# A graph network kernel on one Trainium2 core: the owner matrix made by an integer subtraction and one unsigned comparison, and the second norm's statistics moved one VectorE place back

## The chip, the cores and the metric

The kernel runs on one core of a Trainium2 chip. The metric is device time in microseconds of one execution. Five engines work at the same time, each through its own list of instructions, and wait for each other by semaphores: PE (TensorE, with its weight loads PEld), DVE (VectorE), ACT (ScalarE), POOL (GpSimd) and SP (SyncE, which here only issues DMAs).

## The reference

There are B = 128 graphs of N = 128 nodes with F = 64 features; the hidden width is H = 192.

```python
# layer 0
h = jnp.maximum(_layernorm(x, axis=-1), 0.0)
mask = (adj > 0.0).astype(x.dtype)
W1a, W1b = (W1[:F], W1[F:])
xj_proj = h @ W1a
diff = h[:, :, None, :] - h[:, None, :, :]
e = jax.nn.relu(xj_proj[:, :, None, :] + diff @ W1b + b1)
hm = jnp.einsum('bjkh,bjk->bjh', e, mask)
x = x + hm @ W2 + jnp.sum(mask, axis=-1)[..., None] * b2
# layer 1
h = jnp.maximum(_layernorm(x, axis=-1), 0.0)
x = x + jnp.einsum('bnm,bmf->bnf', adj, h) @ W.T
```

The costly part is the first layer: for every node j the sum over its neighbours k of relu(P[j] + Q[k]), where P = h(W1a + W1b) + b1 and Q = -h W1b, each 192 wide.

## The kernel before, in words

**Edges.** A node has on average some 16 neighbours. The prologue turns the adjacency matrix into codes, a running count along each row, so that "the n-th neighbour of node j" can be found by one comparison. The first 16 neighbours of every node are taken in four chunks of four slots each. For slot s of chunk i, VectorE compares the codes with a constant and gets a one-hot matrix (`hot`, line 790, four graphs at a time); TensorE multiplies it with Q (`gather`, line 400) and adds into a PSUM slot that ScalarE has filled with P (`seed`, line 561). VectorE then takes relu and adds into `acc` (`consume`, line 804: 128 x 384, two slots at a time, two banks for each chunk). The slots form a ring of three in PSUM. The first sums of a graph start from `start`, which GpSimd makes (line 900).

**Owned rows.** Neighbours beyond the 16th go in rows: each node that has any owns as many rows as it needs, three edges to a row, at most 128 rows in a graph. The owner matrix of a graph says which: its element [j, r] is 1 where first_row[j] <= r < end_row[j]. `count_h` holds 0 to 127 along the free dimension in f16. Before, line 838 makes `from_first`, 1 where r >= first_row[j], and line 841 makes `owner`, r < end_row[j] times `from_first`. Both are made one graph ahead, line 838 in chunk 0 of a step and line 841 in chunk 1. TensorE uses `owner` to fetch the codes of the rows (line 442), to transpose it (line 445) and to seed the fifth chunk (line 428). The tables `first_row` and `end_row` are written once in the prologue (lines 783 and 784), from `owned`, the number of rows of each node.

**Second norm.** Graphs are handled in pairs from here. `out_ps` brings the first layer's result of two graphs, and VectorE adds it to x (line 857, chunk 3 of an odd step, signalled as `x1_ready`). In chunk 4 of the same step it takes `bn_stats` of the two graphs (line 861, signalled as `stats2_ready`), and in chunk 0 of the next, even step, behind the first sums, `bn_aggr` (line 826, signalled as `mv_ready`). GpSimd makes the factor and the shift from these (lines 924 to 932), ScalarE normalises (line 618), TensorE aggregates with the adjacency matrix (line 500) and multiplies with W (line 468), and VectorE adds the result to x (line 868, chunk 4 of an even step); SP stores it.

**Order.** The order of each engine's instructions is written out by hand in `step(b, u)`, one step for each graph and engine, with u = b modulo 12, and software-pipelined: step b on VectorE consumes graph b, prepares the one-hot matrices of the next four graphs, the owner matrix of graph b + 1 and the second norm of graphs b - 4 and b - 3. An engine handles its own list in order; a wait holds all that is behind it.

Of the kernel before, what the change touches and what calls it, by code (L numbers as in the profile page):

```python
# [28 lines left out]
F16 = mybir.dt.float16  # L29
I32 = mybir.dt.int32  # L30
ALU = mybir.AluOpType
# [22 lines left out]
def gnn_kernel(nc, x, adjT, W1a, W1b, b1, W2, b2, W3T, CONSTS, out):  # L54


    N, B, F = x.shape
# [12 lines left out]
    with ExitStack() as ctx:  # L70
        def sb(name, shape, dt=F32):
            return ctx.enter_context(nc.sbuf_tensor(name, shape, dt))
# [5 lines left out]
        x_all = sb("x_all", [N, B, F])  # L78
# [18 lines left out]
        count_h = sb("count_h", [N, N], F16)  # L97
# [8 lines left out]
        any_loops = sb("any_loops", [1, 1], I32)  # L106
        loops = sb("loops", [1, 2, B], I32)
        first_row = sb("first_row", [N, B])
        end_row = sb("end_row", [N, B])
        first_code = sb("first_code", [N, B], F16)  # L110
        spare = sb("spare", [N, B])
        h1 = sb("h1", [N, 2, F])
# [19 lines left out]
        owned = scratch[:, 15 * B:16 * B]  # L132
# [4 lines left out]
        coder = scratch[:, 21 * B:22 * B].bitcast(F16)[:, 0:N]  # L137
        mom = sb("mom", [N, 4, B])
        onehot_row = sb("onehot_row", [N, SLOTS, N], F16)
        from_first = sb("from_first", [N, N], F16)  # L140
        owner = sb("owner", [N, 2, N], F16)
        ownerT = sb("ownerT", [N, QUAD, N])
        code_row = sb("code_row", [N, N], F16)
# [12 lines left out]
        stats2 = sb("stats2", [N, 2, 6])  # L156
        mv = sb("mv", [N, 2, 2, 2])
# [15 lines left out]
        tables = bank[-1].rearrange("p (k b) -> p k b", b=B)  # L173
# [45 lines left out]
        from_ready = sem("from_ready")  # L219
# [64 lines left out]
        def exists(b):  # L284
            return not isinstance(b, int) or 0 <= b < B

        def place(u, i):

            return (CHUNKS * u + i) % RING
# [17 lines left out]
        def pairs(b, u, t, d):  # L307

            return (b + d) // 2 + 1 if isinstance(b, int) else t * (BODY // 2) + (u + d) // 2 + 1
# [9 lines left out]
        def wait_apart(eng, semaphore, value):  # L319


            if not isinstance(value, int):
                eng.reg_mov(until[eng.engine], value)
                eng.wait_ge(weights_ready, 1)
                value = until[eng.engine]
            eng.wait_ge(semaphore, value)
# [330 lines left out]
        def _(dve):  # L657
# [122 lines left out]
            nc.vector.tensor_scalar(loops[0:1, 1, :], fits[0:1, :], -float(LOOPED), float(LOOPED), ALU.mult, ALU.add)  # L780
            dve.wait_ge(owned_sums, 1)
            nc.vector.tensor_scalar(loops[0:1, 0, :], tables[0:1, 3, :], float(LOOPED), None, ALU.mult)
            nc.vector.tensor_copy(end_row[:, :], tables[:, 2, :])
            chain(nc.vector.tensor_tensor(first_row[:, :], tables[:, 2, :], owned, ALU.subtract))
            nc.vector.tensor_scalar(first_code[:, :], first_row[:, :], 2.0 * ROW_SLOTS, None, ALU.mult).then_inc(tables_ready, 1)
            dve.wait_ge(tables_ready, 1)
# [14 lines left out]
            def consume(u, to, bank_, first):  # L801

                sums = acc[u % QUAD]
                return nc.vector.scalar_tensor_tensor(sums, slots[to][:, bank_], 0.0, start[:, :, :] if first else sums, ALU.max,  # L804
                                                      ALU.subtract if first else ALU.add)

            def step(b, u, looped=False, t=None):
                main = exists(b)
                at = bass.ds(b + 1, 1)
                for i in range(CHUNKS):  # L810
                    if i == 3 and main and exists(b + 1):
                        dve.wait_ge(p_ready, b + 2)
                        second_part(b + 1, u + 1)
                    if main and i < REGULAR:
                        if i == 0:
                            dve.wait_ge(start_ready, b + 1)
                            if exists(b - 4):
                                dve.wait_ge(transposed, transposes(b - 2))
                        else:
                            dve.wait_ge(summed, b * REGULAR + i)  # L820
                        dve.wait_ge(gathered, b * GATHERS + i * BANKS + 1)
                        consume(u, place(u, i), 0, i == 0).then_inc(half_summed, 1)
                    if i == 0 and u % 2 == 0 and exists(b - 4):
                        wait_apart(dve, stats2_ready, pairs(b, u, t, -4))
                        for g in range(2):
                            last = nc.vector.bn_aggr(mv[:, (u - 4) // 2 % 2, g, :], stats2[:, g, :])
                        last.then_inc(mv_ready, 1)
                    if i < REGULAR:
                        prepare(b, u, i)
                    if main and i < REGULAR:  # L830
                        dve.wait_ge(half_summed, b * REGULAR + i + 1)
                        dve.wait_ge(gathered, b * GATHERS + i * BANKS + 2)
                        consume(u, place(u, i), 1, False).then_inc(summed, 1)
                    if i == 0 and exists(b + 1):

                        if main:
                            dve.wait_ge(owner_ready, b + 1)
                        nc.vector.tensor_scalar(from_first[:, :], count_h[:, :], first_row[:, at], None, ALU.is_ge).then_inc(from_ready, 1)
                    if i == 1 and exists(b + 1):
                        dve.wait_ge(from_ready, b + 2)  # L840
                        nc.vector.scalar_tensor_tensor(owner[:, (u + 1) % 2, :], count_h[:, :], end_row[:, at], from_first[:, :], ALU.is_lt,
                                                       ALU.mult).then_inc(owner_ready, 1)
                    if i == 2 and main:

                        dve.wait_ge(rows_ready, b + 1)
                        for s in range(ROW_SLOTS):
                            last = nc.vector.tensor_scalar(onehot_row[:, s, :], code_row[:, :], 2.0 * (COVERED + s) + 1.0, None,  # L847
                                                           ALU.is_equal)
                        last.then_inc(onehot_row_ready, 1)
                    if i == 3 and u % 2 and exists(b - 3):  # L850

                        dve.wait_ge(xb_ready, pairs(b, u, t, -3))
                        dve.wait_ge(mixed, mixes(b))
                        if exists(b + 1):
                            dve.wait_ge(p_ready, b + 2)
                        pair = bass.ds(b - 3, 2)
                        nc.vector.tensor_tensor(x_all[:, pair, :], x_all[:, pair, :], out_ps, ALU.add).then_inc(x1_ready, 1)
                    if i == 4 and u % 2 and exists(b - 3):
                        wait_apart(dve, x1_ready, pairs(b, u, t, -3))
                        for g in range(2):  # L860
                            last = nc.vector.bn_stats(stats2[:, g, :], x_all[:, b - 3 + g, :])
                        last.then_inc(stats2_ready, 1)
                    if i == 4 and u % 2 == 0 and exists(b - 8):
                        dve.wait_ge(mixed, mixes(b))
                        if exists(b + 1):
                            dve.wait_ge(p_ready, b + 2)
                        pair = bass.ds(b - 8, 2)
                        nc.vector.tensor_tensor(x_all[:, pair, :], x_all[:, pair, :], out_ps, ALU.add).then_inc(y_ready, 1)
# [137 lines left out]
```

## Time and profile before

| | before |
|---|---|
| median of 3 runs | 861.12 us (858.23 to 863.24) |
| the profiled execution, device time | 863.18 us |
| its span, first to last instruction | 861.1 us |
| VectorE busy | 831.3 us (97%), 2908 instructions |
| TensorE busy | 820.6 us (95%) |
| ScalarE busy | 798.5 us (93%) |
| GpSimd busy | 632.8 us (73%) |
| mean granted TensorE clock | 0.978 |

Busy is the time in which an engine had at least one instruction under way. Matmuls are pipelined and their ends are modelled, so that TensorE's busy share says less than the others'. The prologue takes the first 60 us or so, and after 835 us the pipeline drains; the stretch between repeats itself every two graphs.

### The profile page before, as it was taken

To read this page: it belongs to the slowest core of one execution; us is meant where nothing else is said; L and a number is where in the kernel's file an instruction comes from. 1 tells how busy PE (TensorE), PEld (TensorE's weight loads), DVE (VectorE), ACT (ScalarE), POOL (GpSimd) and SP (SyncE) were. 2 spreads that over 40 slices of the span, in tenths; PEclk is the share of its full clock that TensorE was granted. 3 is DMA by queue.
4 is the path that set the end of the run, shared out by engine and by line. 5 is a ranking of instruction groups with operands and counts; after the bars stand their busy time and mean duration, and the time that the engine had idled before them with its cause. 6 is when DMAs were issued, how large, how long until landed. Compare 5 with 4: busy or idle time off the path is not lost.

```text
span 861.1 us, 26682 instructions
## 1 busy us (share of the span) xinstructions
PE 820.6 (95%) x8242; PEld 707.9 (82%) x8243; DVE 831.3 (97%) x2908; ACT 798.5 (93%) x2241; POOL 632.8 (73%) x1164
## 2 busy tenths in 40 slices
PE   3779999999999999999999999999999999999996
PEld 1447888888888888888888888888888888888895
DVE  6989999999999999999999999999999999999993
ACT  4769999999999999999999999999999999999993
POOL 0855777777777877877787778877877777778772
PEclk9779999999999999999999999999999999999996
DMA  9800000000000000000000000000000000000000
GB/s 339 312 1 2 2 14 21 21 14 21 20 20 9 20 21 20 14 21 21 21 8 21 19 21 14 21 20 21 11 18 21 21 17 17 21 20 9 26 2 22
DMA packets 26705, 27.54 MB, mean 32 GB/s; under 512 B 3521, under 2 KB 24513, under 8 KB 25537
## 3 DMA queue, kind: packets, MB, share of 16 engines
q1 hardware_dynamic: 25488, 25.37, 8.7%
q8 instruction: 68, 1.11, 0.5%
q14 instruction: 77, 0.62, 0.2%
q10 hardware_dynamic: 1072, 0.43, 0.2%
HBM read 21.59 MB, written 4.19 MB: 30 GB/s over the span
## 4 chain that ended last, share of the span: by engine, by line
PE 73%; DVE 16%; ACT 4%; issue 4%; DMA 1%; POOL 1%; SPq 0%; ACTq 0%; POOLq 0%; DVEq 0%
PE ring L400 40%; DVE acc L804 11%; PE ring L428 6%; PE prep L457 4%; PE prep L465 3%; PE post L500 3%; PE post L494 3%; PE post L487 2%; PE post L488 2%; PE prep L463 2%; PE prep L468 1%; ACT ring L561 1%; DVE onehot_row L847 1%; DVE onehot_space L790 1%; DMA x_all<-x_nbf_dram 1%
## 5 line engine op out<-in xcount | busy, mean ns | idle before, releaser
L804 DVE SCALAR_TENSOR_TENSOR acc<-ring,acc 128x384 f32<-128x384 f32 x896 | 489.6, 546 | 0.6
L561 ACT COPY ring<-P 128x384 f32<-128x384 f32 x1024 | 463.5, 501 | 28.4 <-DVE acc L804 22.4
L400 PE MATMUL ring<-PQ,onehot_space 128*128 128x192 f16 x4096 | 427.0, 247 | 7.7 <-ACT ring L561 4.1
L400 PEld LDWEIGHTS ring<-PQ,onehot_space 128*128 128x128 f16 x4096 | 322.2, 99 | 60.3 <-issue 15.2
L914 POOL TENSOR_TENSOR row_space<-row_space 128x192 f32<-128x192 f32 x256 | 155.6, 608 | 83.2 <-ACT row_space L599 71.5
L900 POOL TENSOR_SCALAR start<-P,spare 128x192 f32<-128x192 f32 x128 | 136.0, 1063 | 69.7 <-ACT P L611 68.9
L790 DVE TENSOR_SCALAR onehot_space<-mask_all 128x512 f16<-128x512 f16 x512 | 151.8, 299 | 0.0
L428 PE MATMUL ring<-PQ,owner 128*128 128x384 f16 (+1 forms) x512 | 93.9, 306 | 0.0
L400 PE MATMUL ring<-PQ,onehot_row 128*128 128x192 f16 x768 | 84.3, 246 | 0.9 <-DVE onehot_row L847 0.8
L599 ACT ACTIVATE row_space<-ring 128x576 f32<-128x576 f32 x128 | 82.5, 645 | 0.7 <-PE ring L400 0.7
L939 POOL TENSOR_TENSOR PQ<-P,PQ 128x192 f16<-128x192 f32 x128 | 73.8, 576 | 2.7 <-ACT P L611 2.7
L400 PEld LDWEIGHTS ring<-PQ,onehot_row 128*128 128x128 f16 x768 | 65.1, 98 | 9.8 <-DVE onehot_row L847 1.7
L804 DVE SCALAR_TENSOR_TENSOR acc<-ring,start 128x384 f32<-128x384 f32 x128 | 69.6, 544 | 2.7 <-POOL start L900 1.4
L428 PEld LDWEIGHTS ring<-PQ,owner 128*128 128x128 f16 x512 | 50.3, 98 | 18.0
L610 ACT CAST PQ<-prep 128x384 f16<-128x384 f32 x128 | 63.4, 495 | 0.7 <-PE prep L459 0.7
L929 POOL TENSOR_TENSOR rstd<-ve,half_power 128x2 f32<-128x2 f32 x64 | 64.0, 1000 | 0.0
L457 PE MATMUL prep<-w_parts,h1T 128*128 128x384 f16 x256 | 62.9, 328 | 0.9 <-ACT h1T L582 0.9
L618 ACT ACTIVATE h<-x_all,shift,rstd 128x64 f32<-128x64 f32 x128 | 60.3, 471 | 1.1 <-POOL shift L932 1.1
L626 ACT ACTIVATE h<-x_all,shift,rstd 128x64 f32<-128x64 f32 x128 | 58.6, 457 | 0.1
L956 POOL TENSOR_SCALAR h_parts<-h 128x64 f16<-128x64 f32 x128 | 56.2, 439 | 3.1 <-ACT h L626 3.1
L847 DVE TENSOR_SCALAR onehot_row<-code_row 128x128 f16<-128x128 f16 x384 | 54.2, 196 | 0.0
L487 PE MATMUL post<-consts,acc 128*128 128x128 f32 x256 | 49.7, 276 | 1.4 <-issue 1.4
(138 smaller groups left out, 1443.0 us busy)
## 6 DMA issues: line engine op xcount, KB each, us to landing
onehot_space<-adj_kbj_dram SPq DMA_DIRECT2D x8, 1024.0 KB, 17.3
adj_again<-adj_kbj_dram SPq DMA_DIRECT2D x128, 64.0 KB, 2.0
x_all<-x_nbf_dram SPq DMA_DIRECT2D x8, 512.0 KB, 18.1
out_dram<-x_all SPq DMA_DIRECT2D x32, 128.0 KB, 1.9
consts<-consts_dram SPq DMA_DIRECT2D x1, 192.0 KB, 2.4
scratch<-w1a_dram ACTq DMA_DIRECT2D x2, 48.0 KB, 4.2
scratch<-w1b_dram ACTq DMA_DIRECT2D x2, 48.0 KB, 7.0
scratch<-b_dram ACTq DMA_DIRECT2D x1, 96.0 KB, 10.1
```

The lines of the kernel that those rows point to most:

```text
L400: last = nc.tensor.matmul(to, hot(s), parts[:, part, H:2 * H], start=False, stop=(part == 1), skip_group_check=True)
L428: nc.tensor.matmul(slots[place(u, i)][:, bank_, 0:n, :], owner[:, u % 2, :], parts[:, part, 0:H].unsqueeze(1).broadcast_to([N, n, H]), sta ...
L457: nc.tensor.matmul(pq_ps, h1T[:, :], w_parts[:, part, 0:2, order], start=(part == 0), stop=False, skip_group_check=True)
L487: nc.tensor.matmul(head_ps, acc_space[:, (u - 1) // 2 % 2, s, heads[(u - 1) % 2]], ident, start=(s == 0), stop=False, is_transpose=True)
L561: return nc.scalar.copy(slots[to][:, bank_], src.unsqueeze(1).broadcast_to([N, PER_BANK, H]))
L599: nc.scalar.activation(relu_rows[(u - 1) % 2], row_slots[place(u, -1)], ACT.Relu).then_inc(relu_row_ready, 1)
L790: return nc.vector.tensor_scalar(onehot[:, hot_of(u), i, s, :, :], code_kj[:, bass.ds(b, QUAD), :], 2.0 * (SLOTS * i + s) + 1.0, None, ALU ...
L804: return nc.vector.scalar_tensor_tensor(sums, slots[to][:, bank_], 0.0, start[:, :, :] if first else sums, ALU.max, ALU.subtract if first ...
L900: nc.gpsimd.tensor_scalar(start[:, 0, :], P[:, u % 2, :], spare[:, b:b + 1], 0.0, ALU.mult, ALU.max).then_inc(start_ready, 1)
L914: last = nc.gpsimd.tensor_tensor(sums, sums, row[:, s, :], ALU.add)
L929: nc.gpsimd.tensor_tensor(rstd2[:, k, :], ve2[:, :], half_power[:, :].broadcast_to([N, 2]), ALU.pow).then_inc(rstd2_ready, 1)
L939: nc.gpsimd.tensor_tensor(PQ[:, (u + 1) % 2, 1, 0:H], P[:, (u + 1) % 2, :], PQ[:, (u + 1) % 2, 0, 0:H], ALU.subtract).then_inc(p_part_read ...
```

## The change

The owner matrix: `end_row` is replaced by `row_count`, a copy of `owned`. Line 838 writes r - first_row[j] as 16-bit integers instead of a comparison's 0 or 1, and line 841 reads the same bits as unsigned integers and compares them with row_count[j]: a negative difference reads as a large number, so that one comparison stands for the two. That makes line 841 a `tensor_scalar` with one tensor input, where it was a `scalar_tensor_tensor` with two.

The second norm: `bn_stats` goes from chunk 4 of the odd step to chunk 0 of the next even step, behind the first sums, where `bn_aggr` was, and `bn_aggr` goes behind the second sums of that chunk, ahead of line 838. What they wait for and signal stays the same.

```diff
--- before.py
+++ after.py
@@ -106,7 +106,7 @@
         any_loops = sb("any_loops", [1, 1], I32)
         loops = sb("loops", [1, 2, B], I32)
         first_row = sb("first_row", [N, B])
-        end_row = sb("end_row", [N, B])
+        row_count = sb("row_count", [N, B])
         first_code = sb("first_code", [N, B], F16)
         spare = sb("spare", [N, B])
         h1 = sb("h1", [N, 2, F])
@@ -137,7 +137,7 @@
         coder = scratch[:, 21 * B:22 * B].bitcast(F16)[:, 0:N]
         mom = sb("mom", [N, 4, B])
         onehot_row = sb("onehot_row", [N, SLOTS, N], F16)
-        from_first = sb("from_first", [N, N], F16)
+        from_first = sb("from_first", [N, N], mybir.dt.int16)
         owner = sb("owner", [N, 2, N], F16)
         ownerT = sb("ownerT", [N, QUAD, N])
         code_row = sb("code_row", [N, N], F16)
@@ -780,7 +780,7 @@
             nc.vector.tensor_scalar(loops[0:1, 1, :], fits[0:1, :], -float(LOOPED), float(LOOPED), ALU.mult, ALU.add)
             dve.wait_ge(owned_sums, 1)
             nc.vector.tensor_scalar(loops[0:1, 0, :], tables[0:1, 3, :], float(LOOPED), None, ALU.mult)
-            nc.vector.tensor_copy(end_row[:, :], tables[:, 2, :])
+            nc.vector.tensor_copy(row_count[:, :], owned)
             chain(nc.vector.tensor_tensor(first_row[:, :], tables[:, 2, :], owned, ALU.subtract))
             nc.vector.tensor_scalar(first_code[:, :], first_row[:, :], 2.0 * ROW_SLOTS, None, ALU.mult).then_inc(tables_ready, 1)
             dve.wait_ge(tables_ready, 1)
@@ -821,25 +821,30 @@
                         dve.wait_ge(gathered, b * GATHERS + i * BANKS + 1)
                         consume(u, place(u, i), 0, i == 0).then_inc(half_summed, 1)
                     if i == 0 and u % 2 == 0 and exists(b - 4):
-                        wait_apart(dve, stats2_ready, pairs(b, u, t, -4))
+                        wait_apart(dve, x1_ready, pairs(b, u, t, -4))
                         for g in range(2):
-                            last = nc.vector.bn_aggr(mv[:, (u - 4) // 2 % 2, g, :], stats2[:, g, :])
-                        last.then_inc(mv_ready, 1)
+                            last = nc.vector.bn_stats(stats2[:, g, :], x_all[:, b - 4 + g, :])
+                        last.then_inc(stats2_ready, 1)
                     if i < REGULAR:
                         prepare(b, u, i)
                     if main and i < REGULAR:
                         dve.wait_ge(half_summed, b * REGULAR + i + 1)
                         dve.wait_ge(gathered, b * GATHERS + i * BANKS + 2)
                         consume(u, place(u, i), 1, False).then_inc(summed, 1)
+                    if i == 0 and u % 2 == 0 and exists(b - 4):
+                        wait_apart(dve, stats2_ready, pairs(b, u, t, -4))
+                        for g in range(2):
+                            last = nc.vector.bn_aggr(mv[:, (u - 4) // 2 % 2, g, :], stats2[:, g, :])
+                        last.then_inc(mv_ready, 1)
                     if i == 0 and exists(b + 1):
 
                         if main:
                             dve.wait_ge(owner_ready, b + 1)
-                        nc.vector.tensor_scalar(from_first[:, :], count_h[:, :], first_row[:, at], None, ALU.is_ge).then_inc(from_ready, 1)
+                        nc.vector.tensor_scalar(from_first[:, :], count_h[:, :], first_row[:, at], None, ALU.subtract).then_inc(from_ready, 1)
                     if i == 1 and exists(b + 1):
                         dve.wait_ge(from_ready, b + 2)
-                        nc.vector.scalar_tensor_tensor(owner[:, (u + 1) % 2, :], count_h[:, :], end_row[:, at], from_first[:, :], ALU.is_lt,
-                                                       ALU.mult).then_inc(owner_ready, 1)
+                        nc.vector.tensor_scalar(owner[:, (u + 1) % 2, :], from_first[:, :].bitcast(mybir.dt.uint16), row_count[:, at], None,
+                                                ALU.is_lt).then_inc(owner_ready, 1)
                     if i == 2 and main:
 
                         dve.wait_ge(rows_ready, b + 1)
@@ -855,11 +860,6 @@
                             dve.wait_ge(p_ready, b + 2)
                         pair = bass.ds(b - 3, 2)
                         nc.vector.tensor_tensor(x_all[:, pair, :], x_all[:, pair, :], out_ps, ALU.add).then_inc(x1_ready, 1)
-                    if i == 4 and u % 2 and exists(b - 3):
-                        wait_apart(dve, x1_ready, pairs(b, u, t, -3))
-                        for g in range(2):
-                            last = nc.vector.bn_stats(stats2[:, g, :], x_all[:, b - 3 + g, :])
-                        last.then_inc(stats2_ready, 1)
                     if i == 4 and u % 2 == 0 and exists(b - 8):
                         dve.wait_ge(mixed, mixes(b))
                         if exists(b + 1):
```

## Rows read from the trace of the kernel before

**Rows 1.** The page: span, and each engine's busy time, share, instructions.
```profile
span 861.1 us, 26682 instructions
...
PE 820.6 (95%) x8242; PEld 707.9 (82%) x8243; DVE 831.3 (97%) x2908; ACT 798.5 (93%) x2241; POOL 632.8 (73%) x1164
```

**Rows 2.** Busy time by stretch: length, PE, PEld, DVE, ACT, POOL busy, PE clock.
```profile
61.00:800.00 739.00, 731.17 (x7541) 640.78 (x7539) 736.14 (x2517) 716.02 (x2037) 567.03 (x1073) 1.00 0.06 17
```

**Rows 3.** Waits, 100 to 800 us: total us, times, longest us.
```profile
POOL start L900 <- ACT P L611: 58.4, 57, 1.3
...
ACT ring L561 <- DVE acc L804: 18.5, 84, 0.4
PEld ring L400 <- issue: 12.6, 58, 0.4
PEld ring L400 <- ACT ring L561: 7.3, 21, 0.4
...
DVE acc L804 <- PE ring L400: 0.4, 2, 0.2
```

**Rows 4.** Timeline of VectorE, one pair: start us, duration us, instruction.
```profile
403.69 0.27 DVE L857 TENSOR_TENSOR x_all<-x_all,prep 128x128 f32<-128x128 f32 x1
403.99 0.35 DVE L861 BATCH_NORM_STATS2 stats<-x_all 128x6 f32<-128x64 f32 x2
404.26 0.54 DVE L804 SCALAR_TENSOR_TENSOR acc<-ring,start 128x384 f32<-128x384 f32 x1
404.72 0.24 DVE L826 BATCH_NORM_AGGREGATE mv<-stats 128x2 f32<-128x6 f32 x2
404.87 0.26 DVE L790 TENSOR_SCALAR onehot_space<-mask_all 128x512 f16<-128x512 f16 x1
405.05 0.55 DVE L804 SCALAR_TENSOR_TENSOR acc<-ring,acc 128x384 f32<-128x384 f32 x1
405.52 0.25 DVE L838 TENSOR_SCALAR from_first<-count_h,first_row 128x128 f16<-128x128 f16 x1
405.68 0.55 DVE L804 SCALAR_TENSOR_TENSOR acc<-ring,acc 128x384 f32<-128x384 f32 x1
...
406.81 0.35 DVE L841 SCALAR_TENSOR_TENSOR owner<-count_h,end_row,from_first 128x128 f16<-128x128 f16 x1
407.07 0.55 DVE L804 SCALAR_TENSOR_TENSOR acc<-ring,acc 128x384 f32<-128x384 f32 x1
...
409.93 0.27 DVE L868 TENSOR_TENSOR x_all<-x_all,prep 128x128 f32<-128x128 f32 x1
410.12 0.55 DVE L804 SCALAR_TENSOR_TENSOR acc<-ring,start 128x384 f32<-128x384 f32 x1
```

**Rows 5.** Lines 838 and 841: duration in ns, least/median/most.
```profile
L838 DVE TENSOR_SCALAR from_first<-count_h,first_row x128: 235/248/571, 57.6 to 834.4; 128x128 f16<-128x128 f16 x128
...
L841 DVE SCALAR_TENSOR_TENSOR owner<-count_h,end_row,from_first x128: 333/338/365, 57.9 to 835.7; 128x128 f16<-128x128 f16 x128
```

**Rows 6.** VectorE's groups by form: busy us, mean ns of one, idle before.
```profile
L847 DVE TENSOR_SCALAR onehot_row<-code_row 128x128 f16<-128x128 f16 x384 | 54.2, 196 | 0.0
...
L838 DVE TENSOR_SCALAR from_first<-count_h,first_row 128x128 f16<-128x128 f16 x128 | 37.6, 294 | 0.0
...
L757 DVE TENSOR_SCALAR scratch<-code_jk 128x128 int32<-128x128 f16 x1 | 0.3, 305 | 0.1
...
L759 DVE TENSOR_SCALAR scratch<-scratch 128x128 int32<-128x128 int32 x1 | 0.2, 227 | 0.0
...
L779 DVE TENSOR_SCALAR spare<-spare 128x128 f32<-128x128 f32 x1 | 0.2, 226 | 0.0
```

**Rows 7.** Timeline of TensorE just before the even step of the same pair.
```profile
403.06 0.82 PE L400 MATMUL ring<-PQ,onehot_space 128*128 128x192 f16 x8
```

**Rows 8.** Timeline of GpSimd in the even step of the same pair.
```profile
404.94 1.33 POOL L914 TENSOR_TENSOR row_space<-row_space 128x192 f32<-128x192 f32 x2 [1.01 <-ACT row_space L599]
406.35 0.22 POOL L924 TENSOR_SCALAR ve<-mv 128x2 f32<-128x2 f32 x1
```

## The prediction

> **What bounds the kernel now.** I read the page's busy times first, then the busy time by stretch, then who waited for whom in the steady part, and last VectorE's own timeline over one pair of graphs, since the kernel repeats itself every two graphs.
>
> The busy shares leave two candidates: VectorE 97% and TensorE 95%, with ScalarE at 93% [rows 1]. The stretches say which: from 61 to 800 us VectorE is busy 736.14 of 739.00 us [rows 2]. A busy TensorE says less, since the ends of its matmuls are modelled. The waits decide it. Between 100 and 800 us VectorE stood still for the ring's matmuls 0.4 us in all, while ScalarE stood 18.5 us waiting for VectorE's sums, and TensorE's weight loads stood 12.6 + 7.3 us [rows 3]. So the others wait and VectorE doesn't: in the 128 steps, what leaves VectorE's stream leaves the time.
>
> Two limits on that. A VectorE instruction's cost is the distance from its start to the next start, not its duration, since neighbours overlap: the sums instruction at 405.05 lasts 0.55 us, and the next starts 0.47 us after it [rows 4]. And the others are close behind. The wait of POOL's start on ScalarE's P comes once per pair of graphs, 57 times in that stretch, so ScalarE's idle time is 18.5 / 57 = 0.32 us per pair and that of the weight loads 19.9 / 57 = 0.35 us [rows 3]. What is saved on VectorE beyond some 0.32 us per pair would not show.
>
> **The owner matrix.** Two instructions per graph, in place of two. The first (line 838) stays a one-source operation with a per-partition scalar on 128 x 128 two-byte elements; only its operator and the type of its result change, from f16 to int16. I cost that at nothing. The second (line 841) loses its second tensor: a scalar_tensor_tensor becomes a tensor_scalar of the shape of the first. Now the second takes 406.81 to 407.07 = 0.26 us from start to start, the first 405.52 to 405.68 = 0.16 us, both between two sums instructions [rows 4]. So a quiet owner instruction falls from 0.26 to 0.16. It will not always be quiet: the first form's durations go from 235 to 571 ns around a median of 248 ns, while the old owner instruction never leaves 333 to 365 ns [rows 5]. The first form's mean is 294 ns, 46 ns over its median, so something adds about 0.05 us on average [rows 5, 6]. How much of it the new owner instruction will meet no row shows; I take half, as it stands a sums pair later in the step, and so 0.185 us. Gain 0.26 - 0.185 = 0.075 us, for 127 of the 128 graphs (the first is made before the loop fills): 9.5 us. Bounds: no gain at all, if the stalls fill it; and 0.26 - 0.11 = 0.15 us, if it cost as little as the cheapest two-byte tensor_scalar, which with an immediate lasts 196 ns on average, 0.05 us under the first form's median [rows 5, 6].
>
> A page of the Trainium skill speaks against this edit. By "SBUF — State Buffer", section Who interferes with whom, a tensor_scalar that runs on two ports needs a port pair shared with GpSimd, held for a whole instruction, and the loser blocks. By that rule the new owner instruction pays what the first one pays, 0.05 us on average, and the owner's gain is 0.05 x 127 = 6.4 us instead of 9.5. The scatter of [rows 5] agrees for the first form. The same section lets an instruction with two SBUF inputs contend with GpSimd's reads too; the old owner instruction, which has two, shows no such scatter here.
>
> Once, ahead of the loop, a copy from PSUM becomes a copy from SBUF of the same size: some hundredths of a microsecond, nothing.
>
> **The second norm.** The same two statistics and two aggregations per pair of graphs, with the same two waits; nothing is added, and no DMA or queue is passed. Before, the statistics wait for the addition directly in front of them: 403.69 to 403.99 = 0.30 us. The same addition in the other kind of step is followed by an instruction that doesn't need it: 409.93 to 410.12 = 0.19 us [rows 4]. The statistics now come after the first sums of the next step, so that the addition is long over; the aggregations come two instructions behind them, and so their wait costs nothing either. Gain 0.11 us per pair, for 62 of the 64 pairs (the last are in the drain, where nothing lies between): 6.8 us. The moved instructions themselves cost what they cost: the 0.27 us of the two statistics before the sums at 404.26 stand after them, and the 0.15 us of the two aggregations move behind the second sums [rows 4]. Bounds: no gain, if the first sums then have to wait; more than 0.11 is excluded, as only this distance shrinks.
>
> What is late next? The first sums of the even step come 0.11 + 0.27 = 0.38 us earlier, at 403.88. Their matmuls are the first four of the eight that run from 403.06 for 0.82 us [rows 7], so they are done near 403.5, and the second bank is not wanted before 404.8. Then the statistics' results: the aggregations would end near 405.50 instead of 404.96 (first sums 403.88, statistics 404.34, one-hot 404.61, sums 404.79, aggregations 405.26 to 405.50). GpSimd, which waits for them, is busy with the row sums from 404.94 for 1.33 us and takes them up at 406.35 [rows 8]. The cover is 0.85 us; if it were gone, the chain GpSimd norm, GpSimd start, first sums of the odd step would be late by what is missing.
>
> **The sum.** 9.5 + 6.8 = 16.3 us, or 0.26 us per pair, under the 0.32 us that ScalarE leaves. The profiled execution took 863.18 us (span 861.1), so 846.9; it lies 2.1 us over the median of the runs, 861.12, and so the forecast for the median is 844.8, rounded to 845.
>
> **The rivals.** What a measurement can tell from no change is about 0.5%, 4.3 us.
>
> *Port stalls eat the owner's gain.* The new instruction meets GpSimd's work wherever it stands, and costs 0.26 us as before. For it: the 571 ns. Against it: the median of the first form stays at 248 ns, and in the timeline it costs 0.16. Only the norm's 6.8 us are left: 863.2 - 6.8 - 2.1 = 854.3.
>
> *TensorE or ScalarE becomes the bound.* The slack of 0.32 us per pair is a mean; steps differ, and VectorE would begin to wait for the ring in some. If half of the saving goes so: 863.2 - 8.2 - 2.1 = 852.9. For it: the weight loads' idle time is no more than 0.35. Against it: VectorE is never found waiting now.
>
> *The integer form is slow, and the kernel ends slower.* The place is line 838: if writing int16 from f16 drops out of the fast form, it costs what a one-element-a-cycle operation costs. The nearest row is a conversion from f16 to int32, 305 ns [rows 6]; the old owner instruction gives the dearer price, 0.26 us from start to start. Then line 838 loses 0.10 us, the owner instruction gains nothing, and a pair costs 2 x 0.10 - 0.11 = 0.09 us more: over 63 pairs 5.7 us, 863.2 + 5.7 - 2.1 = 866.8. It decides from the point where line 838 loses more than 0.055 us. Against it: int32 to int32 takes 227 ns where f32 to f32 takes 226 [rows 6], so integers as such cost nothing; the 305 ns row also reads its elements far apart. By "Vector Engine (DVE) Microarchitecture Reference", section 5.1, in the Trainium skill, the fast form asks for two-byte operands and doesn't ask whether they are integers; by it this rival falls, and no run so far has a 16-bit integer.
>
> *It does nothing.* The distance at the owner instruction is set by the next sums' wait for the ones before, not by the instruction, and the addition's 0.30 is its own: 861.1. Against it: the first form in the same surroundings takes 0.16, and the other addition 0.19 [rows 4].
>
> **How the numbers follow.** Forecast 0.60, alone good for 838 to 851; stalls 0.12; another bound 0.14; integers slow 0.07; nothing 0.07. The first three are faster by more than 0.5% (below 856.8), 0.86, less 0.02 for stalls and another bound coming together; so faster 0.84, same 0.09, slower 0.07. Low end: the owner at its best bound gives 2 x 0.15 + 0.11 = 0.41 us per pair, of which ScalarE's slack lets through 0.32, over 63 pairs 20.2 us, so 840.9, less the 2.9 us by which the lowest run lies under the median: 838. High end: 854.3 plus the 2.1 us by which the highest run lies over it: 856.4.
>
> **What would show it.** Right: line 838 with a median near 248 ns; the new owner instruction near that, with a scatter; the addition 0.19 us before the first sums; VectorE still without idle time, and ScalarE's 18.5 us shrunk. Wrong: either owner instruction near 300 ns or more at the median, VectorE waiting for the ring's matmuls by microseconds, or GpSimd waiting for the aggregations in every pair.

## The result, and the profile after

| | before | after |
|---|---|---|
| median, runs on the same chip | 861.87 us (27), 857.46 to 866.37 and one of 921.44 | 865.72 us (27), 864.78 to 867.25 |
| ratio, 95% interval | | 1.0047 (1.0035 to 1.0060) |
| the profiled execution, its span | 863.18, 861.1 | 865.28, 863.2 |

One of the 27 runs before, that of 921.44 us, was a slow run, and the ratio leaves it out. The forecast was 845; the kernel is 0.5% slower instead. The page of the changed kernel, span and busy times, and under it the steady part (length, busy time of PE, PEld, DVE, ACT, POOL, granted clock):

```profile
span 863.2 us, 26682 instructions
...
PE 821.2 (95%) x8242; PEld 703.3 (81%) x8243; DVE 835.3 (97%) x2908; ACT 798.6 (93%) x2241; POOL 612.8 (71%) x1164
```

```profile
61.00:800.00 739.00, 729.85 (x7518) 636.00 (x7516) 737.56 (x2507) 713.79 (x2030) 546.07 (x1068) 1.00 0.06 17
```

VectorE is still busy throughout, and 4 us more than in [rows 1]; GpSimd is busy 20 us less. Hold on to these two: no work was added to VectorE or taken from GpSimd.

The waits between 100 and 800 us (total us, times, longest us), and the two owner instructions (duration in ns, least/median/most):

```profile
POOL start L900 <- ACT P L611: 75.0, 57, 1.3
...
ACT ring L561 <- DVE acc L804: 15.6, 55, 0.3
PEld ring L400 <- issue: 14.7, 55, 0.4
PEld ring L400 <- ACT ring L561: 7.6, 27, 0.3
...
DVE acc L804 <- PE ring L400: 0.4, 2, 0.2
```

```profile
L843 DVE TENSOR_SCALAR from_first<-count_h,first_row x128: 210/248/621, 57.8 to 837.8; 128x128 int16<-128x128 f16 x128
...
L846 DVE TENSOR_SCALAR owner<-from_first,row_count x128: 237/240/277, 58.2 to 839.3; 128x128 f16<-128x128 uint16 x128
```

VectorE waits for the matmuls no more than before, 0.4 us [rows 3]. The new owner instruction is all that was hoped for: 240 ns where it took 338 [rows 5], at most 277. Line 843 (838 before) has the median it had, 248 ns, but a tail to 621. The median hides that the line lasts longer in one kind of step than in the other. The timeline of VectorE, from the end of an even step into the odd one, and that of GpSimd beside it:

```profile
408.74 0.54 DVE L852 TENSOR_SCALAR onehot_row<-code_row 128x128 f16<-128x128 f16 x3
409.20 0.34 DVE L721 TENSOR_TENSOR PQ<-prep,PQ 128x192 f16<-128x192 f32 x1
...
409.93 0.38 DVE L790 TENSOR_SCALAR onehot_space<-mask_all 128x512 f16<-128x512 f16 x1
410.23 0.55 DVE L804 SCALAR_TENSOR_TENSOR acc<-ring,acc 128x384 f32<-128x384 f32 x1
410.70 0.27 DVE L868 TENSOR_TENSOR x_all<-x_all,prep 128x128 f32<-128x128 f32 x1
410.90 0.54 DVE L804 SCALAR_TENSOR_TENSOR acc<-ring,start 128x384 f32<-128x384 f32 x1
411.37 0.28 DVE L790 TENSOR_SCALAR onehot_space<-mask_all 128x512 f16<-128x512 f16 x1
...
412.03 0.57 DVE L843 TENSOR_SCALAR from_first<-count_h,first_row 128x128 int16<-128x128 f16 x1
412.52 0.55 DVE L804 SCALAR_TENSOR_TENSOR acc<-ring,acc 128x384 f32<-128x384 f32 x1
412.99 0.38 DVE L790 TENSOR_SCALAR onehot_space<-mask_all 128x512 f16<-128x512 f16 x1
413.29 0.55 DVE L804 SCALAR_TENSOR_TENSOR acc<-ring,acc 128x384 f32<-128x384 f32 x1
```

```profile
408.70 0.94 POOL L900 TENSOR_SCALAR start<-P,spare 128x192 f32<-128x192 f32 x1
409.62 0.55 POOL L939 TENSOR_TENSOR PQ<-P,PQ 128x192 f16<-128x192 f32 x1
...
411.53 0.30 POOL L958 TENSOR_TENSOR h_parts<-h,h_parts 128x64 f16<-128x64 f32 x1
411.95 1.27 POOL L914 TENSOR_TENSOR row_space<-row_space 128x192 f32<-128x192 f32 x2
```

At 412.03 the subtraction takes 0.49 us from start to start, where in the even steps it takes 0.14: GpSimd's row sums (line 914) began at 411.95. The one-hot behind it waits too, 412.99 to 413.29. And so did the row one-hots at 408.74, 0.46 us instead of 0.30; GpSimd's `start` (line 900) had begun at 408.70. Now the same place in the kernel before, first GpSimd, then VectorE:

```profile
408.18 1.22 POOL L900 TENSOR_SCALAR start<-P,spare 128x192 f32<-128x192 f32 x1
...
411.31 0.31 POOL L958 TENSOR_TENSOR h_parts<-h,h_parts 128x64 f16<-128x64 f32 x1
411.57 1.27 POOL L914 TENSOR_TENSOR row_space<-row_space 128x192 f32<-128x192 f32 x2
```

```profile
408.20 0.39 DVE L847 TENSOR_SCALAR onehot_row<-code_row 128x128 f16<-128x128 f16 x3
408.51 0.35 DVE L721 TENSOR_TENSOR PQ<-prep,PQ 128x192 f16<-128x192 f32 x1
...
411.37 0.29 DVE L838 TENSOR_SCALAR from_first<-count_h,first_row 128x128 f16<-128x128 f16 x1
411.58 0.55 DVE L804 SCALAR_TENSOR_TENSOR acc<-ring,acc 128x384 f32<-128x384 f32 x1
```

There line 900 takes 1.22 us instead of 0.94, and VectorE's row one-hots 0.31. The two meet in both kernels; one of them waits, GpSimd 0.28 us there and VectorE 0.15 here. (That one waits for the other is read from which of them is long; experiments 2 to 4 test it.) Behind line 900 GpSimd's chain runs without a gap into the row sums, so that a GpSimd that comes first here is early at the row sums as well, and meets the subtraction there; one that comes second begins them at 411.57, 0.2 us after the subtraction at 411.37. The mean distances from start to start on VectorE, from the timelines between 100 and 800 us (56 or 57 steps of each kind):

| place | before | after |
|---|---|---|
| owner instruction, each step | 0.26 | 0.16 |
| addition in front of the norm, odd | 0.31 | 0.21 |
| line 838/843, odd | 0.27 | 0.46 |
| line 838/843, even | 0.16 | 0.14 |
| one-hots of chunk 1, odd; even | 0.22; 0.20 | 0.30; 0.24 |
| one-hots of chunk 0, odd; of chunk 3, even | 0.29; 0.25 | 0.21; 0.29 |
| row one-hots, even | 0.36 | 0.45 |
| two steps | 12.29 | 12.34 |

So 0.29 us per pair of steps was saved, a little more than the 0.26 of the forecast, and about 0.35 was lost again at other lines. The duration of line 900 in the even step tells which pattern a pair is in. Before, it was 1.16 or 1.22 us in 42 of 58 pairs between 100 and 800 us, VectorE first, and line 838 lasted 0.23 to 0.29 us in the odd step behind it; 1.06 or 1.07 us in 14, where both were held up, and line 838 lasted 0.56 or 0.57 in 13 of them. After, it was 0.93 to 0.96 us in all 58, and line 843 lasted 0.56 or more behind all but four of them. Below, the pattern with VectorE first is called the cheap one, and the other two, with GpSimd first or both held up, the dear ones.

### The profile page after: what moved, and what is told of

It is laid out like the page before. It is cut to its first block, busy times and chain, and to the rows that moved or that the text cites. A ratio compares the mean times of both kernels' runs of the same rounds, so it can differ in the third digit from the quotient of the medians.

```text
span 863.2 us, 26682 instructions
## 1 busy us (share of the span) xinstructions
PE 821.2 (95%) x8242; PEld 703.3 (81%) x8243; DVE 835.3 (97%) x2908; ACT 798.6 (93%) x2241; POOL 612.8 (71%) x1164
## 4 chain that ended last, share of the span: by engine, by line
DVE 68%; issue 13%; PE 12%; ACT 3%; POOL 2%; DMA 1%; SPq 0%; ACTq 0%; POOLq 0%; DVEq 0%
DVE acc L804 48%; PE ring L400 6%; DVE onehot_space L790 6%; DVE PQ L721 3%; DVE onehot_row L852 3%; DVE stats L826 2%; DVE from_first L843 2%; DVE x_all L868 2%; POOL rstd L965 1%; DMA x_all<-x_nbf_dram 1%; PE ring L428 1%; DVE owner L846 1%; ACT row_space L599 1%; PE ring L379 1%; ACT ring L561 1%
## 5 line engine op out<-in xcount | busy, mean ns | idle before, releaser
L400 PEld LDWEIGHTS ring<-PQ,onehot_space 128*128 128x128 f16 x4096 | 318.5, 99 | 67.1 <-issue 17.9
L914 POOL TENSOR_TENSOR row_space<-row_space 128x192 f32<-128x192 f32 x256 | 152.1, 594 | 88.3 <-ACT row_space L599 71.5
L900 POOL TENSOR_SCALAR start<-P,spare 128x192 f32<-128x192 f32 x128 | 129.0, 1008 | 87.7 <-ACT P L611 86.8
L790 DVE TENSOR_SCALAR onehot_space<-mask_all 128x512 f16<-128x512 f16 x512 | 155.6, 306 | 0.0
L939 POOL TENSOR_TENSOR PQ<-P,PQ 128x192 f16<-128x192 f32 x128 | 70.1, 547 | 2.7 <-ACT P L611 2.7
L852 DVE TENSOR_SCALAR onehot_row<-code_row 128x128 f16<-128x128 f16 x384 | 58.3, 206 | 0.0
L929 POOL TENSOR_TENSOR rstd<-ve,half_power 128x2 f32<-128x2 f32 x64 | 56.4, 881 | 0.0
L956 POOL TENSOR_SCALAR h_parts<-h 128x64 f16<-128x64 f32 x128 | 54.2, 424 | 2.9 <-ACT h L626 2.9
```

The lines of the kernel that those rows point to most:

```text
L400: last = nc.tensor.matmul(to, hot(s), parts[:, part, H:2 * H], start=False, stop=(part == 1), skip_group_check=True)
L790: return nc.vector.tensor_scalar(onehot[:, hot_of(u), i, s, :, :], code_kj[:, bass.ds(b, QUAD), :], 2.0 * (SLOTS * i + s) + 1.0, None, ALU ...
L900: nc.gpsimd.tensor_scalar(start[:, 0, :], P[:, u % 2, :], spare[:, b:b + 1], 0.0, ALU.mult, ALU.max).then_inc(start_ready, 1)
L914: last = nc.gpsimd.tensor_tensor(sums, sums, row[:, s, :], ALU.add)
L939: nc.gpsimd.tensor_tensor(PQ[:, (u + 1) % 2, 1, 0:H], P[:, (u + 1) % 2, :], PQ[:, (u + 1) % 2, 0, 0:H], ALU.subtract).then_inc(p_part_read ...
```

## The experiments

The *port theory*: a VectorE instruction that begins while GpSimd is reading SBUF waits for it, and the change has moved VectorE onto GpSimd's work. The *integer theory*: writing int16 is what is slow. The *norm theory*: the moved statistics cost by themselves. And always possible: TensorE or ScalarE allow no more. The runs come in three series, experiments 1 and 2, 3, and 4, each with the kernel before beside it. Its medians there are 854.6, 859.8 and 865.3 us, so medians are compared within a series. Between series the ratios have to serve, but they carry this variation along: the changed kernel itself kept to 865.72 and 864.45 us in the two series that have it.

**1. The two parts apart.** Kernel one has the changed lines of the owner matrix with the norm as before, kernel two the reverse.

> The owner matrix as in the changed kernel, the second norm as before. Port theory (a VectorE tensor_scalar that begins while GpSimd is reading waits for it, and VectorE, being earlier, now meets the row sums): both owner instructions lose nothing of their own, 0.16 us each when quiet, but part of the 12.7 us saved goes back through waits on line 838 in odd steps and on the one-hots: 851 to 862. Integer theory (writing int16 is slow): line 838 is also long in even steps, over 0.25 us, and the time is 862 to 868. Norm theory (the moved statistics are what costs): the owner's gain comes whole, 849.

> The second norm as in the changed kernel, the owner matrix as before, in f16. Port theory: VectorE is earlier by 0.11 us in the odd steps and line 838 meets the row sums in f16 too; durations near 0.55 us in the odd steps, 857 to 866. Integer theory: no integer, so the norm's 6.8 us show, 855. Norm theory: slower than before, 866 or more, with line 838 as before.

Owner matrix alone: 844.83 us, ratio 0.9895 (0.9878 to 0.9913). Norm alone: 877.04 us, ratio 1.0258 (1.0237 to 1.0280). The first is faster and the second far slower than the port theory had it; by the numbers the norm theory wins. But it had line 838 as before, and that is not so. Integers are out: with f16 the norm kernel has the same tail at the same line, 0.46 us on average in the odd steps and 0.14 in the even ones.

```profile
L843 DVE TENSOR_SCALAR from_first<-count_h,first_row x128: 215/252/639, 57.9 to 849.7; 128x128 f16<-128x128 f16 x128
```

And the mark of the patterns goes with the time: line 900 of the even step lasts 1.21 or 1.22 us, as below in GpSimd's timeline, in 55 of 58 pairs of the first kernel, and 0.93 to 0.95 in 53 of 57 of the second.

```profile
412.62 1.22 POOL L900 TENSOR_SCALAR start<-P,spare 128x192 f32<-128x192 f32 x1
```

**2. GpSimd's row sums shortened**, in the changed kernel and in the kernel before. They go over 2 of 192 columns, so that the sums of the owned rows are left out while every instruction and wait stays.

```diff
-                        last = nc.gpsimd.tensor_tensor(sums, sums, row[:, s, :], ALU.add)
+                        last = nc.gpsimd.tensor_tensor(sums[:, 0:2], sums[:, 0:2], row[:, s, 0:2], ALU.add)
```

> The changed kernel with GpSimd's row sums (line 914) cut to 2 of 192 columns, so that the owned rows' sums are left out but every instruction and wait stays. Port theory: line 838 in odd steps falls from 0.46 to about 0.16 us from start to start, and with the one-hots' waits on row sums (6 us) the time falls by some 20 to 25 us, to 840 to 846. Another engine as the bound: VectorE's waits become waits for the ring's matmuls and the time stays over 857. Integer theory: line 838 stays long in odd steps, 860 or more.

> The kernel before with the row sums cut in the same way. Port theory: its waits on the row sums (8 us in the profile) go, 852 to 856, so that the changed kernel cut in the same way is 10 to 16 us faster than this one: the gain that was forecast. Another engine as the bound: no difference between the two cut kernels.

843.70 us (ratio 0.9881, 0.9863 to 0.9898) and 847.17 us (0.9921, 0.9903 to 0.9939). In the changed kernel the subtraction falls to 0.16 us in the odd steps; so the row sums were what it waited for. But the kernel before came out under its 852 to 856, and the two cut kernels differ by 3.5 us and not by 10 to 16: with these meetings gone, something else takes over, in the waits of the first:

```profile
POOL ve L924 <- DVE mv L837: 18.4, 58, 0.6
ACT ring L561 <- DVE acc L804: 8.4, 46, 0.3
...
DVE acc L804 <- PE ring L400: 3.4, 14, 0.3
```

VectorE waits for the matmuls 3.4 us instead of 0.4, and in each pair GpSimd now waits for the aggregations.

**3. One form, one order, and an earlier addition.** All with the changed kernel again beside them. The subtraction as a two-input form; GpSimd made second at the row sums; and, on the owner matrix alone, the addition in front of the last sums of chunk 3.

```diff
-  nc.vector.tensor_scalar(from_first[:, :], count_h[:, :], first_row[:, at], None, ALU.subtract).then_inc(from_ready, 1)
+  nc.vector.scalar_tensor_tensor(from_first[:, :], count_h[:, :], first_row[:, at], ones_h[:, :], ALU.subtract,
+                                 ALU.mult).then_inc(from_ready, 1)
...
   pool.wait_ge(relu_row_ready, b)
+  if u % 2 and exists(b + 1):
+      pool.wait_ge(from_ready, b + 2)
```

> The changed kernel unchanged, beside the next three on the same chip. Port theory: the pattern of waits repeats itself in every pair and belongs to the order of the instructions, so the time is again 864 to 867, and line 838's successor is long in the odd steps alone. If the pattern were an accident of one execution or one chip, the time would come out under 860 here.

> The changed kernel with the subtraction into integers written as a scalar_tensor_tensor, times a tile of ones, in the same place. Port theory, if a form that takes 0.26 us and showed no scatter in the old owner instruction is free of the wait: 0.26 us from start to start in every step, 0.20 less in odd and 0.12 more in even steps, 850 to 862. Norm theory in its plain form (the moved statistics cost by themselves, and the waits are only where it shows): the time stays at 864 or more, and other instructions take the wait over.

> The changed kernel with one wait more: in odd steps GpSimd begins its row sums only after the subtraction into integers, so that VectorE comes first. Nothing on VectorE is changed. Port theory: the subtraction falls from 0.46 to 0.16 us in the odd steps, and the time by 0.25 to 0.3 us per pair, to 843 to 852. Norm theory, or another engine as the bound: 860 or more, GpSimd's later sums make something else late.

> The owner matrix as in the changed kernel, the statistics and aggregations where they were, but the addition before them moved in front of the last sums of chunk 3, so that its wait is hidden without moving the norm to the next step. If TensorE's share leaves room: 0.11 us per pair, 6.8 us less than the kernel with the owner matrix alone, ratio to before near 0.982. If that kernel is already at the next bound: no difference from it, 0.988 to 0.991. Port theory adds that a new collision can turn it into a loss.

The changed kernel: 864.45 us, 1.0047 (1.0032 to 1.0063), as before; it is no accident. The two-input form: 856.86 us, 0.9956 (0.9936 to 0.9976), but not for the reason given; it waits as well, up to 702 ns, 0.49 us from start to start in the odd steps. What was gained stands at other lines: the row one-hots of the even steps take 0.33 us instead of 0.45, the one-hots of chunk 1 in the odd steps 0.20 instead of 0.30.

```profile
L843 DVE SCALAR_TENSOR_TENSOR from_first<-count_h,first_row,ones_h x128: 310/340/702, 57.9 to 829.1; 128x128 int16<-128x128 f16 x128
```

GpSimd second at the row sums: 854.03 us, 0.9924 (0.9896 to 0.9953), 2 us over the expected range. The subtraction is quiet, 0.17 us in the odd steps, and the wait does its work in each pair (GpSimd's row sums stand at line 916 there):

```profile
L843 DVE TENSOR_SCALAR from_first<-count_h,first_row x128: 217/239/290, 57.5 to 826.1; 128x128 int16<-128x128 f16 x128
```

```profile
POOL row_space L916 <- DVE from_first L843: 28.2, 58, 1.0
```

One wait on GpSimd, nothing changed on VectorE, and 10 us are back; that the meeting costs is shown. Not all came back, for now the one-hots of chunk 1 meet the row sums, 0.42 us instead of 0.30. The early addition lost: 876.51 us, 1.0181 (1.0153 to 1.0210), though no part of the norm crossed into the next step; its addition is quiet (it waits for nothing, 0.20 us), but line 900 lasts 0.93 to 0.98 us in all 57 pairs, GpSimd first, and the subtraction 459 ns on average over all steps. So moving the statistics is not needed for the loss; an edit that lets one addition come earlier is enough.

**4. GpSimd made second at line 900**, in even steps, in four kernels. The question is whether this one meeting decides the later ones (the *hinge theory*) or each stands by itself.

```diff
                         pool.wait_ge(summed, b * REGULAR + 1)
+                        if u % 2 == 0:
+                            pool.wait_ge(onehot_row_ready, b + 1)
                         start_sums(b + 1, u + 1)
```

> The changed kernel with one wait more on GpSimd: in even steps the start of the next graph's sums (line 900) begins only after VectorE's three row one-hots. Hinge theory (who comes first at this one meeting decides the rest of the pair, since GpSimd's chain behind it runs without a gap into the row sums): the subtraction falls to 0.16 us in odd steps, the one-hots of chunks 1 and 3 to 0.20 us, though none of these meetings is touched, and the time to 842 to 848. If each meeting stands by itself: only the 0.14 us per pair at the row one-hots goes, 855 to 858, and the subtraction stays at 0.46.

> The norm's move alone, with the same wait. Hinge theory: the pattern that costs 22 us there goes too, and the 0.11 us per pair of the norm's move shows: 846 to 853, below the kernel before. If each meeting stands by itself, or if the move costs by itself: 865 or more.

> The kernel before with the same wait. Hinge theory: it had both patterns in turn, 42 pairs of one and 14 of the other; now it has the cheaper one throughout, 849 to 856, and its runs spread less. If each meeting stands by itself: 1 to 3 us less than before.

> The owner matrix alone, with the same wait. Hinge theory: it was in the cheaper pattern already, so that the wait changes nothing, 842 to 847. If holding GpSimd back costs by itself: 850 or more.

| with the wait | median | ratio, interval |
|---|---|---|
| changed kernel | 850.69 | 0.9815 (0.9767 to 0.9863) |
| norm alone | 850.44 | 0.9823 (0.9778 to 0.9869) |
| kernel before | 847.92 | 0.9796 (0.9751 to 0.9841) |
| owner matrix alone | 841.40 | 0.9717 (0.9672 to 0.9761) |

The hinge theory holds where it was sharpest: no instruction and no wait of the odd steps is changed, and yet the subtraction falls from 0.46 to 0.19 us in the changed kernel, and the norm alone goes from 1.0258 to 0.9823. The owner matrix alone came out just under its 842 to 847. The kernel before gains too, more than expected, with this wait (us, times, longest):

```profile
POOL start L900 <- DVE onehot_row L847: 35.5, 58, 0.9
POOL start L900 <- ACT P L611: 25.3, 58, 0.6
```

The wait does more than settle who comes first. It holds line 900 back by 0.6 us or more, where GpSimd as second had lost 0.28, so that GpSimd is later at the row sums too: the subtraction of the kernel before starts mostly 0.68 us ahead of them, where it was 0.20 in the cheap pattern without the wait. What the order is worth by itself shows in the trace of the kernel before, where no wait was added. From the first sums of an even step to those of the next, the 14 pairs with both held up take 12.75 us on average, and 40 pairs with VectorE first 12.15. One of each stands here side by side, 12.77 and 12.13 us, with the first sums at 404.26 [rows 4] between; line 900 of the first is that at 395.41, and of the second that at 408.18, 1.22 us:

```profile
391.49 0.54 DVE L804 SCALAR_TENSOR_TENSOR acc<-ring,start 128x384 f32<-128x384 f32 x1
...
416.39 0.54 DVE L804 SCALAR_TENSOR_TENSOR acc<-ring,start 128x384 f32<-128x384 f32 x1
```

```profile
395.41 1.06 POOL L900 TENSOR_SCALAR start<-P,spare 128x192 f32<-128x192 f32 x1
```

The pattern with the wait is not free of meetings either: the row one-hots of the odd steps take 0.35 us in the changed kernel and 0.41 or 0.42 in the other three, where the kernel before takes 0.31.

The changed kernel missed its 842 to 848. It has a new meeting, the one-hots of chunk 0 in the odd steps against GpSimd's addition of the bias (line 952 there), VectorE first, then GpSimd:

```profile
404.45 0.58 DVE L790 TENSOR_SCALAR onehot_space<-mask_all 128x512 f16<-128x512 f16 x1
404.95 0.54 DVE L804 SCALAR_TENSOR_TENSOR acc<-ring,acc 128x384 f32<-128x384 f32 x1
```

```profile
402.54 0.93 POOL L900 TENSOR_SCALAR start<-P,spare 128x192 f32<-128x192 f32 x1 [0.60 <-DVE onehot_row L852]
...
404.43 0.46 POOL L952 TENSOR_TENSOR x_all<-x_all,bias 128x128 f32<-128x128 f32 x1
```

The one-hots at 404.45 take 0.50 us from start to start, begun 0.02 us after line 952; on average they take 0.39, against 0.20 in the kernel before with the same wait. The changed kernel as a whole gains nothing against that one: 850.69 us against 847.92. Its owner instructions and its addition save 0.26 us per pair there; the new meeting takes 0.18 of it back, and the first sums of the odd step, which come 0.31 us behind the addition in front of them instead of 0.21, 0.10.

And with the wait at line 900 the norm's move alone gains nothing either: 850.44 against 847.92. The place is the one that the forecast asked about, the first sums of the even step. VectorE, then TensorE, of the norm's kernel:

```profile
410.14 0.27 DVE L862 TENSOR_TENSOR x_all<-x_all,prep 128x128 f32<-128x128 f32 x1
410.48 0.56 DVE L804 SCALAR_TENSOR_TENSOR acc<-ring,start 128x384 f32<-128x384 f32 x1
```

```profile
409.85 0.82 PE L400 MATMUL ring<-PQ,onehot_space 128*128 128x192 f16 x8
```

The addition at 410.14 has 0.34 us to the first sums, on average 0.35 over 58 pairs, where 0.19 is the quiet value and the kernel before has 0.30: the matmuls of the first sums only began at 409.85, and the first four of the eight take half of the 0.82 us, to about 410.3. The owner matrix's gain came to 847.92 - 841.40 = 6.5 us in this series. Its owner instruction, and the waits:

```profile
L841 DVE TENSOR_SCALAR owner<-from_first,row_count x128: 236/243/278, 57.4 to 815.4; 128x128 f16<-128x128 uint16 x128
```

```profile
ACT ring L561 <- DVE acc L804: 10.0, 61, 0.3
PEld ring L400 <- issue: 6.3, 31, 0.3
DVE acc L804 <- PE ring L400: 1.4, 5, 0.4
```

## Why the prediction was wrong, point by point

**VectorE bounds the kernel.** By its busy time that stays right, 737.56 us of 739.00 after the change. What failed is the sentence drawn from it, that what leaves VectorE's stream leaves the time. An instruction that waits for GpSimd inside its own span, as the subtraction at 412.03 with its 0.57 us, counts as busy, so that a full VectorE was in part a waiting one, and the stream refilled itself with such waits.

**"I cost that at nothing"** (line 838) is the step that failed. Its own cost is nothing, 0.14 us in even steps; what it meets is not. The sum took out VectorE's time and held what it meets fixed. In the odd steps the line went from 0.27 to 0.46 us, which is 0.19 of the 0.35 lost per pair. The prediction had the mechanism as a rival, with 0.12, but put the stalls into the new owner instruction, which meets next to none, and let them eat the gain at most; they fell on instructions that nobody had edited, and there was no such ceiling. The rule of the Trainium skill's "SBUF — State Buffer", section Who interferes with whom, which was weighed there, is of this kind: one of the two engines holds a shared port pair, and the other blocks. Experiments 3 and 4 agree with it, also for an instruction with two SBUF inputs (702 ns), for which the old owner instruction had shown no trace; that it is the ports, no run here shows.

**The owner's 9.5 us.** Right in kind, 0.26 to 0.16 us, better than the 0.185 taken. In time 6.5 us with the wait at line 900, and 9.8 without (854.6 to 844.83), where the pattern may also have changed for the better: VectorE is first in 55 of 58 pairs there, and in 42 of 58 in the one trace of the kernel before. With the wait the rest went into the slack: the addition of the even steps has 0.29 us to the next sums instead of 0.21 in the kernel before with the same wait. Whether the 0.32 us per pair that ScalarE was said to leave is the limit stays open: two steps take 12.29 us before, 12.07 with the wait at line 900, and 11.98 with the owner's edit too, 0.31 in all, and ScalarE still stands 10.0 us for VectorE's sums.

**The norm's 6.8 us.** The distance shrank as forecast, 0.31 to 0.21. As a gain it failed twice. Alone it puts the kernel into a dear pattern, 22 us; "more than 0.11 is excluded" bounded the gain, and the lower bound "no gain" excluded a loss without a reason. And with the wait at line 900, the answer to "what is late next" fails: the margin of 0.4 us between the matmuls and the first sums was read from a pair behind a dear meeting, that of line 900 at 395.41. One pair later, behind a cheap one, the addition comes 0.36 us after the first of the matmuls, and not 0.63 (403.06 to 403.69):

```profile
415.81 0.27 DVE L857 TENSOR_TENSOR x_all<-x_all,prep 128x128 f32<-128x128 f32 x1
```

```profile
415.45 0.82 PE L400 MATMUL ring<-PQ,onehot_space 128*128 128x192 f16 x8
```

In the norm's kernel with the wait, first sums that had to wait began 0.63 us after the first of these matmuls (409.85 to 410.48). Going by that, an estimate, first sums 0.19 us behind the addition would have had 0.19 us to spare in the prediction's pair, and be 0.08 us too early in this one. Nearly all pairs with VectorE first in the kernel before are of its kind, so that most of the 0.11 us was not to be had there. The cover of the aggregations, 0.85 us, held: GpSimd did not wait for them after the change, and does when the row sums are cut short.

**The range** took its high end from a rival with stalls in one place, and nothing in it let a saving turn into a loss. The slower side was given to integers, which cost nothing: in the even steps the subtraction takes 0.14 us from start to start, and so does the comparison in f16 in the norm's kernel.

**Open.** The wait at line 900 takes back what the norm's move lost. Why the whole change still gains nothing with the wait is put down to the two losses named in experiment 4 by their distances alone; no run takes them away. Nor is it known what tips the meeting at line 900. The recorded starts of line 900 and of the row one-hots lie 0.02 or 0.03 us apart where VectorE came first and 0.03 or 0.04 where GpSimd did; that is too little for such rows to say what the change did to the arrival, and only the outcome is visible.

## What to carry to other kernels

A saving on an engine that shares a resource with another moves all that is behind it in time: before counting it, look up which of the other engine's instructions each later one will now meet, and price the meeting for whoever comes second. Where the two recorded starts at a meeting lie within some hundredths of a microsecond, as here, write the order down with a wait; here one wait on an engine with time to spare was worth 2% to the kernel before, and with the owner matrix's edit alone 2.8%, in a series where the kernel before took 865.3 us. Against its 854.6 us in another series the same times are 0.8% and 1.5%. Test the parts of a change one at a time: one of these was worth 1%, and the other cost 2.6%, in the series with 854.6 us.

## What the runs showed that I had not expected

One and the same set of VectorE instructions takes 875.0 or 848.5 us (the spans of the norm's kernel without and with the wait), by one wait on GpSimd that turns the order at one instruction in each pair of steps. A 128 x 128 tensor_scalar from f16 to int16, or from uint16 to f16, lasts what the f16 form lasts: 210 and 237 ns at the least, where the f16 form takes 215 in the norm's kernel and 235 before [rows 5]. And two kernels that are nearly always in one pattern vary less from run to run than the kernel before: 864.78 to 867.25 in 27 runs of the changed kernel, 847.81 to 849.29 in 6 of the kernel before with the wait, against 859.75 to 872.19 in 11 runs beside these. The changed kernel with the wait varies more, 846.21 to 852.48; there the subtraction of the odd steps starts 0.2 us ahead of the row sums in some pairs and 0.7 in others.
